# A ring of nine slots for the upper halves of the images, and full rows in every transfer

**Profile.** The page is one execution under the profiler, slowest core; times in us unless marked ns, Lnnn a source line. Parts: engine busy times, 40 slices in busy tenths (PEclk is TensorE's granted clock), DMA queues, the critical chain, the costliest instruction groups (busy, mean ns, idle before and its releaser), DMA issues. The chain is left out here.

```text
span 1206.2 us, 29512 instructions
## 1 busy us (share of the span) xinstructions
PE 1009.0 (84%) x12310; PEld 705.6 (58%) x12310; DVE 841.2 (70%) x1939; ACT 530.9 (44%) x933; POOL 548.0 (45%) x514
## 2 busy tenths in 40 slices
PE   3579889798897979879797998979889797898976
PEld 1327557384673847557384674748567384664856
DVE  6777785767768676776867868577676867768641
ACT  2254453534435353453635336254453634446341
POOL 3573452716436162552716337162552717346271
PEclk9779999899998988989999998989999899998988
DMA  9956196794959759496894949769495984949075
GB/s 326 324 164 188 42 340 182 243 307 115 311 170 317 228 178 301 131 328 190 250 309 117 317 151 321 225 200 315 119 319 175 286 278 146 295 148 340 25 245 145
DMA packets 334179, 274.75 MB, mean 228 GB/s; under 512 B 68512, under 2 KB 333664, under 8 KB 333792
## 3 DMA queue, kind: packets, MB, share of 16 engines
q1 hardware_dynamic: 332032, 271.92, 72.1%
q0 software_dynamic: 1056, 0.54, 0.3%
q10 hardware_dynamic: 960, 0.41, 0.1%
HBM read 137.02 MB, written 134.75 MB: 225 GB/s over the span
## 5 line engine op out<-in xcount | busy, mean ns | idle before, releaser
L362 PE MATMUL bank<-wconv,gn 128*128 128x192 f16 (+2 forms) x5904 | 427.0, 232 | 2.4 <-issue 1.6
L362 PEld LDWEIGHTS bank<-wconv,gn 128*128 128x128 f16 x5904 | 401.9, 99 | 43.3 <-issue 39.4
L835 DVE BATCH_NORM_STATS2 stats<-img 128x6 f32<-128x512 f32 x512 | 309.8, 682 | 53.2 <-DMA img<-in_x_dram 53.2
L722 POOL TENSOR_TENSOR img<-img,half 128x512 f32<-128x512 f32 x192 | 239.7, 1274 | 187.8 <-ACT half L648 186.9
L970 DVE TENSOR_TENSOR img<-bank,img 128x512 f32<-128x512 f32 x320 | 202.9, 685 | 94.5 <-PE bank L499 92.1
L397 PE MATMUL bank<-img,cf 128*32 128x512 f32 x1024 | 164.2, 771 | 86.0 <-DMA img<-in_x_dram 58.4
L700 POOL TENSOR_TENSOR gn<-half,gn 128x512 f16<-128x512 f32 x144 | 150.3, 1044 | 85.7 <-ACT gn L578 85.5
L648 ACT ACTIVATE half<-bank 128x512 f32<-128x512 f32 x192 | 106.2, 597 | 181.6 <-PE bank L499 180.0
L499 PE MATMUL bank<-shared,et 32*128 32x512 f32 x1024 | 148.0, 659 | 35.1 <-DVE img L970 32.2
L789 DVE SCALAR_TENSOR_TENSOR img<-bank,nu,img 128x512 f32<-128x512 f32 x144 | 97.5, 695 | 103.2 <-PE bank L362 101.5
L706 POOL TENSOR_TENSOR erow<-erow,ecol 32x260 f32<-32x260 f32 x16 | 10.9, 680 | 290.9 <-ACT ecol L586 290.9
(11 more groups left out here) (114 smaller groups left out, 798.9 us busy)
## 6 DMA issues: line engine op xcount, KB each, us to landing
img<-in_x_dram SPq DMA_DIRECT2D x100, 1024.0 KB, 10.5
out_dram<-img SPq DMA_DIRECT2D x96, 1024.0 KB, 8.9
out_dram<-img SPq DMA_DIRECT2D x32, 520.0 KB, 5.0
out_dram<-img SPq DMA_DIRECT2D x32, 504.0 KB, 6.8
img<-in_x_dram SPq DMA_DIRECT2D x28, 520.0 KB, 4.7
img<-in_x_dram SPq DMA_DIRECT2D x28, 504.0 KB, 5.0
img<-in_mix_dram SPq DMA_DIRECT2D x2, 1024.0 KB, 6.5
halo<-img POOLq DMA_DIRECT2D x32, 16.5 KB, 3.8
```

The costliest lines, as they stand in the source:

```text
L362: last = nc.tensor.matmul(conv_ps(u)[:, at:at + (hi - lo) * C], gn[:, gh, j, 2 - a:2 - a + P], wconv[:, wh, a, lo * C:hi * C], start=(j == ...
L722: nc.gpsimd.tensor_tensor(part, part, half[:, copied % 3, :], ALU.add).then_inc(x1_pool, 1)
L835: last = nc.vector.bn_stats(stats[:, c, :], img[k][:, :, c, :])
```

**Starting point.**

- time, median of 3 (range): 1204.93 us (1203.79 to 1205.16)
- the profiled execution's own time, its span: 1208.1 us, 1206.2 us
- TensorE (PE) busy, mean granted clock: 1009.0 us (84%), 0.929
- VectorE (DVE) busy: 841.2 us (70%)
- DMA: queue of the loads and stores, share of 16 engines: 72.1%
- statistics L835, x512: busy, idle before for loads: 309.8 us, 53.2 us
- column sums L397, x1024: busy, idle before for loads: 164.2 us, 58.4 us
- convolution additions L789, x144: busy, mean of one: 97.5 us, 695 ns

**Task.**

```python
# --- layer 0 (conv_preact) ---
x = x + _L0_conv_ref(_gn(x), L0_conv_w_real, L0_conv_w_imag)
# --- layer 1 (conv_preact) ---
x = x + _L1_conv_ref(_gn(x), L1_conv_weight, L1_conv_bias, 1, 1)
return x

# _L0_conv_ref
x_ft = jnp.fft.fft2(x, axes=(-2, -1))
x_sub = x_ft[:, :, :m1, :m2]
out_sub = jnp.einsum('bimn,iomn->bomn', x_sub, weight[:, :, :m1, :m2])
out_ft = out_ft.at[:, :, :m1, :m2].add(out_sub)
return jnp.fft.ifft2(out_ft, axes=(-2, -1)).real

# _L1_conv_ref: FFT size 512, output cut to 256x256 from the middle of the transform
fout = jnp.einsum('bihw,oihw->bohw', fx, wf)
sp = jnp.fft.ifft2(fout, norm='ortho').real
sh = (fft_H - out_h) // 2
out = sp[:, :, sh:sh + out_h, sw:sw + out_w]
return out + bias[None, :, None, None]
```

**Change tried.**

`img` becomes 17 slots of one piece each: four for the lower half of even samples, four for that of odd samples, and nine in between that the upper halves' pieces go through as a ring. The first piece of a sample's upper half is loaded into the slot whose piece was stored one sample earlier; each further piece is loaded into the slot of the piece before it in the order of use. The transfers of parts of rows are gone. Where a sample's upper half wraps around the ring's end (6 of 16 samples), the addition of the convolution and the copy of the halo are done in two parts. To make room, `halo` and `erow` share a tile, `junk` lies in `stats`, and `sel` is narrower.

```diff
-        img = [sb(f"img{k}", [P, 2, C, W], f32) for k in range(2)]
+        img = sb("img", [P, 17, 8, W], f32)
...
+        def slot(n, t, q):
+
+            return 13 * (n % 2) + q if t == 1 else 4 + (q - 3 - 4 * n) % 9
...
+        def upper_runs(n):
+
+            cuts = [0] + [q for q in range(1, 4) if slot(n, 0, q) != slot(n, 0, q - 1) + 1] + [4]
+            return [(8 * q0, 8 * q1, img[:, slot(n, 0, q0):slot(n, 0, q0) + q1 - q0].rearrange("p q c w -> p (q c) w"))
+                    for q0, q1 in zip(cuts, cuts[1:])]
...
                 for i in range(2):
-                    sp.dma_start(erow[:, i, :], img[1 - k][i:i + 1, 1, :, 0:OUTW]).then_inc(erow_in, 16)
+                    sp.dma_start(erow[:, i, :], lower(n - 1)[i:i + 1, :, 0:OUTW]).then_inc(erow_in, 16)
+                if load:
+                    if n > 1:
+                        sp.wait_ge(high_stored[0], 16 * (n - 1))
+                    fetch(n + 1, 0, 3)
 
                 sp.wait_ge(x1_dve, N_DVE * n)
                 sp.wait_ge(x1_pool, N_ACT * n)
-                for q in QS[0:2]:
-                    send(q, OUTW, W, right_stored[q])
                 if load:
-                    sp.wait_ge(halo_in, 32 * n)
-                    for q in QS[0:2]:
-                        sp.wait_ge(right_stored[q], 16 * n)
-                        fetch_part(q, OUTW, W)
-
                     sp.wait_ge(packed_first, 2 * n)
                     sp.wait_ge(packed, 7 * n)
                     sp.wait_ge(erow_in, 32 * n)
                     for q in QS:
                         sp.wait_ge(low_stored[q], 16 * n)
-                        fetch(n + 1, 1 - k, 1, q)
+                        fetch(n + 1, 1, q)
 
                 sp.wait_ge(conv_added, 9 * n)
-                wide_to = (W, W, OUTW, OUTW)
-                send(QS[0], 0, wide_to[QS[0]], high_stored[QS[0]])
-                for i, q in enumerate(QS):
+                if load:
+                    sp.wait_ge(halo_in, HALO_IN[n])
+                sp.dma_start(outr[n - 1, 0, 3], piece(n - 1, 0, 3)).then_inc(high_stored[3], 16)
+                for q in QS[1:4]:
+                    sp.dma_start(outr[n - 1, 0, q], piece(n - 1, 0, q)).then_inc(high_stored[q], 16)
                     if load:
-                        sp.wait_ge(high_stored[q], 16 * n)
-                        fetch_part(q, 0, wide_to[q])
-                    for to in QS[1:3] if i == 0 else QS[3:4] if i == 1 else ():
-                        send(to, 0, wide_to[to], high_stored[to])
+                        sp.wait_ge(high_stored[q + 1], 16 * n)
+                        fetch(n + 1, 0, q)
...
-                x1 = img[k][:, 0, :, 16 * u:16 * u + w]
                 ps = conv_ps(u)[:, 0:w * C].rearrange("p (w o) -> p o w", o=C)
-                nc.vector.scalar_tensor_tensor(x1, ps, col(nu, BETA), x1, ALU.mult, ALU.add).then_inc(conv_added, 1)
+                for c0, c1, upper in upper_runs(n):
+                    x1 = upper[:, :, 16 * u:16 * u + w]
+                    last = nc.vector.scalar_tensor_tensor(x1, ps[:, c0:c1], col(nu, BETA), x1, ALU.mult, ALU.add)
+                last.then_inc(conv_added, 1)
```

More of the change, by code:

```diff
@@ L77, in bass_spectral_then_conv @@
         half = sb("half", [P, 3, 512], f32)
-        halo = sb("halo", [C, 2, 4 * NBLK], f32)
-        erow = sb("erow", [C, 2, OUTW], f32)
+        rows = sb("rows", [2 * C, 2, 4 * NBLK], f32)
+        erow, halo = rows[0:C, :, 0:OUTW], rows[C:2 * C]
         ecol = sb("ecol", [C, 2, 4 * NBLK], f32)
@@ L82, in bass_spectral_then_conv @@
         prod_sum = sb("prod_sum", [32, 2, C], f32)
-        junk = sb("junk", [P, 3 * C], f32)
+        junk = stats[:, :, :].rearrange("p c s -> p (c s)")[:, 0:3 * C]
         wconv = sb("wconv", [P, 2, K3, 8 * C], f16)
@@ L93, in bass_spectral_then_conv @@
         mask_g = sb("mask_g", [P, C], f32)
-        sel = sb("sel", [32, 2 * P], f32)
+        sel = sb("sel", [32, P + 1], f32)
         nu = sb("nu", [P, 12], f32)
@@ L97, in bass_spectral_then_conv, with lower, both, piece @@
         bank = [ctx.enter_context(nc.psum_tensor(f"bank{k}", [P, 512], f32)) for k in range(8)]
-        wraw = img[1][:, 0].rearrange("p c w -> p (c w)")[:, 0:2 * 2048].rearrange("p (r f) -> p r f", r=2)
+        def slot(n, t, q):
+            return 13 * (n % 2) + q if t == 1 else 4 + (q - 3 - 4 * n) % 9
+        def lower(n):
+            return img[:, slot(n, 1, 0):slot(n, 1, 0) + 4].rearrange("p q c w -> p (q c) w")
+        def upper_runs(n):
+            cuts = [0] + [q for q in range(1, 4) if slot(n, 0, q) != slot(n, 0, q - 1) + 1] + [4]
+            return [(8 * q0, 8 * q1, img[:, slot(n, 0, q0):slot(n, 0, q0) + q1 - q0].rearrange("p q c w -> p (q c) w"))
+                    for q0, q1 in zip(cuts, cuts[1:])]
+        def both(n, q):
+            a, b = sorted(slot(n, t, q) for t in range(2))
+            return img[:, a:b + 1:b - a]
+        def piece(n, t, q):
+            return img[:, slot(n, t, q)]
+        wraw = img[:, slot(1, 0, 0):slot(1, 0, 0) + 2].rearrange("p s c w -> p s (c w)")
         wide = half[:, :, :].rearrange("p a b -> p (a b)")[:, 0:K3 * TAPW * C]
@@ L179, in bass_spectral_then_conv @@
         low_stored = [sem(f"low_stored{q}") for q in range(4)]
-        right_stored = [sem(f"right_stored{q}") for q in range(4)]
         high_stored = [sem(f"high_stored{q}") for q in range(4)]
@@ L219, in bass_spectral_then_conv @@
         outr = out.rearrange("b (q c) (t p) w -> b t q p c w", q=4, t=2)
-        FIRST_LOAD, NEXT_LOAD = 32, (32, 32, 48, 48)
+        HALO_IN = [32 * sum(len(upper_runs(i)) for i in range(n)) for n in range(samples + 1)]
         LAST = samples - 1
@@ L251, in _, with fetch, turn_over @@
             sp.dma_start(nu[:, BIAS_CD:BIAS_CD + 1], bias_p).then_inc(taps_in, 16)
-            def fetch(b, k, t, q):
-                sp.dma_start(img[k][:, t, 8 * q:8 * q + 8, :], xr[b, t, q]).then_inc(loaded[k][q], 16)
+            def fetch(n, t, q):
+                sp.dma_start(piece(n, t, q), xr[n, t, q]).then_inc(loaded[n % 2][q], 16)
             for q in QS:
                 for t in range(2):
-                    fetch(0, 0, t, q)
+                    fetch(0, t, q)
             for q in QS:
-                fetch(1, 1, 1, q)
+                fetch(1, 1, q)
+            for q in QS[0:2]:
+                fetch(1, 0, q)
             sp.wait_ge(weights_done, 1)
[L263 to L273, removed]
+            for q in QS[2:4]:
+                fetch(1, 0, q)
+            def turn_over(n, load):
                 sp.wait_ge(x1_dve, N_DVE * (n - 1) + dve_done(4))
@@ L277, in turn_over @@
                 if n == samples:
-                    sp.wait_ge(halo_in, 32 * n)
+                    sp.wait_ge(halo_in, HALO_IN[n])
                 for q in QS:
-                    sp.dma_start(outr[n - 1, 1, q], img[1 - k][:, 1, 8 * q:8 * q + 8, :]).then_inc(low_stored[q], 16)
+                    sp.dma_start(outr[n - 1, 1, q], piece(n - 1, 1, q)).then_inc(low_stored[q], 16)
                 if n > 1:
@@ L316, in _ @@
             for n in range(1, samples + 1):
-                turn_over(n, n % 2, n < LAST)
+                turn_over(n, n < LAST)
             for q in range(4):
                 sp.wait_ge(low_stored[q], 16 * samples)
-                if q >= 2:
-                    sp.wait_ge(right_stored[q], 16 * samples)
                 sp.wait_ge(high_stored[q], 16 * samples)
@@ L391, in step @@
                 for i, q in enumerate(QS):
-                    pe.wait_ge(loaded[k][q], FIRST_LOAD + NEXT_LOAD[q] * use)
+                    pe.wait_ge(loaded[k][q], 32 * use + 32)
                     if i > 0 or has_prev:
@@ L398, in step @@
                                 bank[0][32 * j:32 * j + 32, :], cf[:, t, :],
-                                img[k][:, t, 8 * q + j:8 * q + j + 5:4, :], start=(t == 0), stop=(t == 1))
+                                img[:, slot(n, t, q), j:j + 5:4, :], start=(t == 0), stop=(t == 1))
                     last.then_inc(cols_mm, 1)
@@ L553, in pack @@
                     act.wait_ge(prods_ready, n + 1)
-                src = img[k][:, 1, :, COL0 + 16 * v:COL0 + 16 * v + 16].rearrange("p c w -> p w c")
+                src = lower(n)[:, :, COL0 + 16 * v:COL0 + 16 * v + 16].rearrange("p c w -> p w c")
                 nc.scalar.activation(pk[:, v, :].rearrange("p (w c) -> p w c", c=C), src, ACT.Copy).then_inc(packed_first, 1)
@@ L676, in pack @@
                 j0, j1 = CORNER[v]
-                src = img[k][:, 1, :, COL0 + 4 * j0:COL0 + 4 * j1].rearrange("p c w -> p w c")
+                src = lower(n)[:, :, COL0 + 4 * j0:COL0 + 4 * j1].rearrange("p c w -> p w c")
                 nc.gpsimd.tensor_copy(pk[:, v % 2, 0:P * (j1 - j0)].rearrange("p (w c) -> p w c", c=C), src)\
@@ L720, in step @@
                         pool.wait_ge(s_copied, N_ACT * n + copied + 1)
-                        part = img[k][:, t, 8 * a + 2 * j:8 * a + 2 * j + 2, :].rearrange("p c w -> p (c w)")
```

(20 more changed lines are left out.)

**Forecast.** VectorE, starved by late loads, was taken to set the pace where the change acts: 1205 - 59 (saved wait) + 5 (additions) = 1151 us. With a little wait perhaps remaining, it predicted 1153 us, 8 times in 10 between 1140 and 1176.

**After the run.** The edit saved 3.1% of the run time.

The changed kernel takes 1167.47 us (median of 4 runs, 1164.57 to 1173.11) beside 1205.05 us before: a ratio of 0.969, 95% interval 0.964 to 0.974. The profiled execution's span is 1167.6 us at a mean granted clock of 0.939.

The account below looks back on a forecast made before the run.

Parts of the forecast that it names:

- main term: At VectorE's statistics, nearly all the wait for upper-half loads goes: 4.2 us on 14 samples, 59 us.
- Where the limit lies: Between one sample's last residual additions and the next's moments, VectorE sets the pace and idles 0.76, 2.64 and 1.03 us.
- The mechanism of the ring: A ninth slot lets the first piece load long before; the second's load goes out at about 580.5 instead of 586.96.
- The forecast of the second load: Second piece's load, issued at about 580.5, arrives about 586 behind one more store; VectorE wants it at about 588.5.
- the third load: Third piece's load, behind one store, arrives at about 591; VectorE wants it at about 593.
- the larger stores: At the run's end, four pieces instead of three pieces' worth are stored behind the last addition, about 3 us.
- The additions, 5 us in all: Added time: 2 us for convolution additions split by the ring and about 3 us for stores at the end.
- The split additions: In six samples each convolution addition becomes two; two of nine lie on the chain, at 0.2 us, 2 us in all.
- TensorE's work behind the group norm's moments: Behind the moments, TensorE's work and its order were to stay as before.
- TensorE's clock, the way to a slower end: Granted clock falling from 0.93 to 0.86 would add 82 us to TensorE's busy time, about 1233 us; slower 0.07.
- The link to less idling: TensorE's mean granted clock might fall from 0.93 to 0.86 as the engine idles less.

**Why the prediction was right in its direction and too large in its main term.**

The main cause of the gain is that VectorE's statistics wait less for the loads of the upper halves. It waited 67.7 us for image loads before and 29.9 us after, 37.8 us less, and the span fell by 38.6 us. In eight kernels whose spans ran from 1160 to 1294 us, the span less this wait stayed between 1129 and 1150 us.

Where the limit lies: right. The prediction placed it in VectorE's starts behind three late loads.

The mechanism of the ring: right. The first piece's load leaves the burst of transfers that starts with the last convolution addition, and the second piece's load left 4.6 us behind the burst's first store, where 4.1 were forecast and 10.6 were measured before. With the ring and the whole rows kept, but the first piece's load put back into the burst, the kernel took 1214.4 us, 47 us more than the changed one and a little more than before.

The step that failed is the size of the main term, 59 us of saved wait, which came out at 37.8 us. The prediction let the second and third pieces' loads arrive about 10 and 15 us behind the first store, some 2 us before VectorE wants them. It gave the second load 5.5 us from issue to landing; in one sample of the changed kernel TensorE, waiting for it, started 8.1 us behind its issue (561.92 to 570.04). The third piece was first used 19.5 us behind the first store (557.34 to 576.87), 2.0 us after VectorE wanted it. The forecast of the second load, two megabytes (a store and a load) in 5.5 us, asks for 381 GB/s; in those 8.1 us the DMA engines moved 309 GB/s, and 2.5 MB instead of two. For the third load they moved 4.0 MB in the 11.0 us from issue to use, where the prediction put one store ahead of it. Over the whole burst they were busy for 0.99 of the time and moved 323 GB/s (263 before, busy for 0.88). The prediction also charged the larger stores only at the end of the run: in every burst the first two pieces now go out as 1 MB each, where the old kernel stored 520 KB of each there, and the first store held back its load for 4.6 us instead of 3.7. So the wait at the first piece went from 11.9 us to nothing and that at the second from 39.1 to 6.7 us, but that at the third grew from 14.5 to 21.2 us, where the prediction had nearly all of it go.

The wait at the third piece comes from its place in the queue: with its load issued ahead of the store before it, this wait vanished, but the fourth piece came late, and 17.4 us of waiting and 1161.4 us remained. Sorting alone hardly helps a burst that is full.

What the prediction left out is the other half of the change, the rows. It had no term for them, yet the gain holds only with long ones: with the ring's order and rows of 520 and 504 bytes in all four pieces the kernel took 1272.9 us, slower than before, and its burst moved 238 GB/s; with rows of 512 bytes it took 1203.2 us, the time of the kernel before. Whole rows without the ring were slower too, 1299.3 us, since the parts that the old kernel moved ahead of time then came into the burst. The old kernel's short rows were the price of moving those parts early; the ring moves a whole piece early and pays no such price. So whole rows do not give the gain without the ring, nor does the ring with short rows in all four pieces. How much the ring would give with short rows in two pieces, as the old kernel has them, was not measured, so the gain is not divided between the two halves.

The additions, 5 us in all: about right where they show. Behind the last convolution addition the span now runs 14.6 us (1153.04 to 1167.6) instead of 12.0 us (1194.18 to 1206.2), 2.5 us more where 3 were forecast. The split additions raised VectorE's busy time on that line from 97.5 to 104.3 us; how much of it lies on the path was not isolated. One cost was missed: the last sample's halo copy kept VectorE waiting 8.1 us instead of 5.4. It did so as well without the ring when all rows were whole, so the copies split by the ring are not the reason.

That the span fell by as much as the wait, although costs were added, is partly luck. At the residual additions VectorE waited 84.4 us for TensorE instead of 92.1, a gain of 7.7 us that the prediction did not have, as it let TensorE's work behind the group norm's moments stay; its cause was not isolated.

TensorE's clock, the way to a slower end: it did not happen. The mean granted clock went from 0.929 to 0.939. The link to less idling did not show either: the clock was lowest, 0.887, in the kernel whose VectorE waited longest (145.6 us), and highest, 0.948, in the one with the shortest span (1160.4 us).

**What to carry to other kernels.**

Where a burst of stores and loads ends a stage, count for each load the bytes ahead of it in the queue, at the rate that the burst itself shows, against the moment when its reader wants it. A spare buffer of one piece is worth what one load outside the burst saves every later one in it. Splitting transfers within their rows to send parts early paid here as long as nothing better was at hand: without it the kernel took 1299.3 instead of 1205.1 us. A spare buffer that sends a whole piece early, in whole rows, did better, at 1167.5 us. Splitting transfers along whole rows was free.

**What the runs showed of the hardware.**

Rows of half the length cost more than was expected, and it matters how they are halved. The queue's packets took these shares of the span, first in the changed kernel, with all rows of 1024 bytes, then with the upper halves (half of all bytes) in rows of 512 bytes, then with them in rows of 520 and 504 bytes (packets, MB, share of 16 engines):

```profile
q1 hardware_dynamic: 269632, 271.91, 70.5%
```

```profile
q1 hardware_dynamic: 402752, 271.92, 75.6%
```

```profile
q1 hardware_dynamic: 402752, 271.92, 81.2%
```

Times the spans of 1167.6, 1201.8 and 1274.1 us that is 823, 909 and 1035 us. The five kernels with whole rows alone, however ordered, lie between 822 and 835 us. Taking the half that stayed whole as 412 us, the other half took 1.21 times as long in rows of 512 bytes and 1.51 times as long in rows of 520 and 504 bytes, for as many packets as with 512. Whether the 504 bytes or the odd starts make the second step was not tried. Nor is 1.51 a fixed price of such rows: in the kernel before, which has them in a quarter of all bytes and moves part of those ahead of the burst, the packets took 0.721 x 1206.2 = 870 us, which is 1.23 times as long for that quarter.

The Trainium skill, page "DMA: Bandwidth & Descriptors", section "Specifications", puts the smallest transfer for line rate at 512 bytes, with a read-modify-write below. That the mixture with 504-byte rows is slowest agrees with it, but the rows of 512 bytes were not at the rate of the 1024-byte ones in this case, where the measurement decides: one burst moved 276 GB/s with them and one of the changed kernel 323. The same page, section "Why small descriptors are slow (HBM only)", names a fixed overhead of about 3 cycles per packet beside one cycle per 32 bytes; by that, an estimate, rows of 512 bytes would take (16 + 3) x 2 / (32 + 3) = 1.09 times as long as rows of 1024, less than the 1.21 measured.

The number of transfers was free: twice as many on the upper halves, with whole rows, took 1164.65 us, beside 1167.47 us of the changed kernel.
